# Low halves of the adjacency tiles written in place over seven raw buffers, with another order of units, visits and steps

## The diff under test

Seven buffers `raw` take the place of four, and the six `a_low` halves go: VectorE writes the low half over the raw half that it read. A buffer that held a product unit is then loaded again when TensorE is through with its low matmuls (`pe_half`), no longer when VectorE is through with its subtraction (`dve_half`); VectorE's wait for a free `a_low` half is gone. The choice of buffers counts a product unit as used six units longer. The order of the sweep's units and of the visits is another (the numbers of units and of product-units stay), and so are the offsets of the steps. In the diff the lines of the passes and most of the offsets are left out.

```diff
@@ -16,8 +16,9 @@
 BANK = 512
 CH = GC // BANK
 CB = BANK // P
-RAW = 4
-HIGH, LOW = 6, 6
+RAW = 7
+HIGH = 6
+PRODUCT_LAG = 6
 EPS = 1e-5
...
-SWEEP_ORDER = ("0F 0F 0F 0F 0S 0V 10 0S 0S 0S 0S 0V 0V 0V 0D 1S 10 1V 0D 0S 0V 0S 0D 10 0D 1S 10 20 20 1S 1V 20 30 1S 1S 30 1V 2S 21 1S 20 21 1V 1V 21 2S 1V 30 2V 30 21 31 2V 2S 31 2V 31 32 31 2S 2V 3V 32 3S 32 3S 32 3S")
+SWEEP_ORDER = ("0F 0F 0F 0S 0F 10 0S 0S 0S 0V 0S 0V 0D 1V 0V 0S 10 0D 0S 1S 0V 0V 0D 10 1S 0D 1S 10 20 1V 20 20 30 1S 30 1S 2S 1V 1S 20 1S 21 21 1V 21 2S 30 1V 30 2S 21 31 2V 31 2S 31 31 2V 2S 32 2V 3V 32 3S 32 3S 32 3S")
...
@@ -103,18 +104,20 @@
 
 def slots():
 
-    out, used = [], [-1] * (RAW + HELD)
+    out, used, held_by = [], [-1] * (RAW + HELD), [-1] * HELD
     for unit, (g, j, k, products, sums) in enumerate(LOADS):
         if sums == SUMS_ON["F"]:
             out.append(RAW + k)
         elif sums == "held":
             out.append(out[LOADS.index((g, j, k, [], SUMS_ON["F"]))])
         else:
-            kept = [LOADS[u][4] == SUMS_ON["F"] and u == used[s] for s, u in enumerate(used) if s >= RAW and u >= 0]
-            spare = unit < SWEEP - VU and len(kept) == HELD
+            kept = [u >= 0 and LOADS[u][4] == SUMS_ON["F"] for u in held_by]
+            spare = unit < SWEEP - VU and min(held_by) >= 0
             free = list(range(RAW)) + [RAW + i for i in range(HELD) if spare and not kept[i]]
             out.append(min(free, key=lambda s: used[s]))
-        used[out[-1]] = unit
+        if out[-1] >= RAW:
+            held_by[out[-1] - RAW] = unit
+        used[out[-1]] = unit + (PRODUCT_LAG if products else 0)
     return out
 
 
...
-PROJECT_AT = {L0: 2, L2: 2, L2T: 2, L3: 3}
+PROJECT_AT = {L0: 2, L2: 3, L2T: 1, L3: 4}
-RESIDUAL_AT = {L0: 5, L1: 13, L2: 6, L2T: 6, L3: 6}
-LOW_AT = {L0: 8, L1: 16, L2: 13}
+RESIDUAL_AT = {L0: 5, L1: 11, L2: 6, L2T: 6, L3: 7}
+LOW_AT = {L0: 8, L1: 16, L2: 14}
-PART_SUM_AT = [3, 0, 1, 0, 2, 1, 1, 0, 0, 0, 0]
-PART_HIGH_AT = [1, 1, 3, 2, 4, 4, 2, 2, 2, 3, 3]
-PART_LOW_AT = [2, 2, 2, 1, 0, 3, 2, 2, 2, 3, 3]
+PART_SUM_AT = [3, 1, 1, 0, 3, 1, 2, 0, 0, 0, 1]
+PART_HIGH_AT = [0, 1, 2, 2, 5, 5, 2, 2, 2, 3, 3]
+PART_LOW_AT = [2, 1, 2, 1, 1, 4, 2, 3, 3, 3, 3]
-X_AFTER = (7, 1, 36, 37)
+X_AFTER = (4, 1, 36, 38)
-SPAN = {L0: 4, L1: 11, L2: 4, L2T: 3, L3: 5}
+SPAN = {L0: 3, L1: 10, L2: 4, L2T: 1, L3: 1}
...
@@ -333,12 +336,15 @@
             return ctx.enter_context(nc.semaphore(name))
 
 
-        raw = sb("raw", [P, RAW, JB * GC])
+        with nc.sbuf_tensor("raw", [P, RAW, JB * GC], F32) as raw:
+            pass
+        a_low = sb("a_low", [P, RAW, JB * GC], F32R)
         a_high = sb("a_high", [P, HIGH, GC], F32R)
-        a_low = sb("a_low", [P, LOW, GC], F32R)
 
         x = sb("x", [P, NB, F])
         with nc.sbuf_tensor("held", [P, HELD, JB * GC], F32) as held:
+            pass
+        with nc.sbuf_tensor("held_low", [P, HELD, JB * GC], F32R) as held_low:
             pass
         h_high = [None, sb("h_high1", [P, NB, F], F32R)]
         h_low = [None, sb("h_low1", [P, NB, F], F32R)]
@@ -394,6 +400,11 @@
         def landed_in(unit):
             slot = SLOT[unit]
             return raw[:, slot, :] if slot < RAW else held[:, slot - RAW, :]
+
+        def low_in(unit):
+
+            slot = SLOT[unit]
+            return a_low[:, slot, :] if slot < RAW else held_low[:, slot - RAW, :]
 
         def bank(i):
             return E[:, i, :]
@@ -560,7 +571,7 @@
                 old = last_use_before(unit)
                 if old is not None:
                     if LOADS[old][3]:
-                        sp.wait_ge(dve_half, JB * (SPLIT_NO[old] + 1))
+                        sp.wait_ge(pe_half, JB * (SPLIT_NO[old] + 1))
                     elif LOADS[old][4] == SUMS_ON["S"]:
                         sp.wait_ge(act_summed, same_kind_before(old) + 1)
                     else:
@@ -1057,8 +1068,7 @@
                     for jb in range(JB):
                         h = JB * s + jb
                         dve.wait_ge(act_half, h + 1)
-                        wait(dve, pe_half, h - LOW + 1)
-                        nc.vector.tensor_tensor(a_low[:, h % LOW, :], new[:, bass.ts(jb, GC)],
+                        nc.vector.tensor_tensor(low_in(unit)[:, bass.ts(jb, GC)], new[:, bass.ts(jb, GC)],
                                                 a_high[:, h % HIGH, :].bitcast(F32), ALU.subtract).then_inc(dve_half, 1)
                 elif sums == SUMS_ON["F"]:
                     n = 2 * same_kind_before(unit)
@@ -1208,7 +1218,7 @@
                         for jb in range(JB):
                             b = j * GB + k * JB + jb
                             last = nc.tensor.matmul(acc[:, r.bank, bass.ts(c, BANK)], h_high[LAYER[r.p] % 2][:, b, :],
-                                                    a_low[:, (JB * s + jb) % LOW, bass.ts(c, BANK)],
+                                                    low_in(unit)[:, jb * GC + c * BANK:jb * GC + (c + 1) * BANK],
                                                     start=False, stop=unit == r.last and jb == JB - 1)
                         if c == 0 and r.last == unit and r in HANDED_NO:
                             last.then_inc(first_chunk_closed, 1)
@@ -1249,14 +1259,14 @@
                     if sums == "rows":
                         last_of_row = unit == SHARED[g][-1] and jb == JB - 1
                         for c in range(CH):
-                            last = nc.tensor.matmul(bank(row_bank(g) + c), ones_r[:, :], a_low[:, (JB * s + jb) % LOW, bass.ts(c, BANK)],
+                            last = nc.tensor.matmul(bank(row_bank(g) + c), ones_r[:, :], low_in(unit)[:, jb * GC + c * BANK:jb * GC + (c + 1) * BANK],
                                                     start=False, stop=last_of_row)
                         if last_of_row:
                             last.then_inc(row_done, 1)
                     for r in mine:
                         for c in range(CH):
                             last = nc.tensor.matmul(acc[:, r.bank, bass.ts(c, BANK)],
-                                                    h_high[LAYER[r.p] % 2][:, b, :], a_low[:, (JB * s + jb) % LOW, bass.ts(c, BANK)],
+                                                    h_high[LAYER[r.p] % 2][:, b, :], low_in(unit)[:, jb * GC + c * BANK:jb * GC + (c + 1) * BANK],
                                                     start=False, stop=unit == r.last and jb == JB - 1)
                     last.then_inc(pe_half, 1)
 
```

More of the change, by code:

```diff
@@ L60, in sweep @@
     return out
-PASSES = [[(2, 2, [L0]), (3, 3, [L0]), (2, 3, [L0]), (1, 1, [L0]), (1, 3, [L0, L1]), (1, 2, [L0, L1]), (0, 2, [L0]), (0, 3, [L0, L1]), (0, 1, [L0, L1]), (0, 2, [L1])], [(2, 1, [L1]), (3, 2, [L1]), (0, 0, [L1]), (2, 3, [L1]), (1, 0, [L1]), (1, 1, [L1]), (2, 2, [L1]), (2, 0, [L1, L2]), (3, 0, [L1, L2]), (3, 3, [L1]), (3, 1, [L1, L2])], [(3, 1, [L2T]), (3, 0, [L2T]), (3, 2, [L2T]), (2, 0, [L2T]), (2, 1, [L2T]), (3, 3, [L2T]), (3, 2, [L2]), (3, 3, [L2]), (2, 3, [L2T]), (2, 1, [L2]), (2, 2, [L2T]), (2, 2, [L2]), (2, 3, [L2, L3]), (1, 0, [L2T]), (1, 1, [L2T]), (1, 3, [L2T]), (1, 2, [L2T]), (1, 2, [L2]), (1, 1, [L2]), (1, 2, [L3]), (1, 3, [L2, L3]), (1, 0, [L2]), (0, 0, [L2T]), (0, 1, [L2T]), (0, 2, [L2T]), (0, 3, [L2T]), (0, 2, [L3]), (0, 2, [L2]), (0, 3, [L2]), (0, 1, [L2, L3]), (0, 0, [L2]), (0, 3, [L3])], [(3, 1, [L3]), (1, 1, [L3]), (3, 3, [L3]), (1, 0, [L3]), (3, 0, [L3]), (3, 2, [L3]), (2, 2, [L3]), (0, 0, [L3]), (2, 1, [L3]), (2, 0, [L3])]]
+PASSES = [[(2, 2, [L0]), (3, 3, [L0]), (2, 3, [L0]), (1, 1, [L0]), (1, 3, [L0, L1]), (1, 2, [L0, L1]), (0, 3, [L0, L1]), (0, 2, [L1]), (0, 1, [L0]), (0, 2, [L0]), (0, 1, [L1])], [(2, 3, [L1]), (3, 2, [L1]), (0, 0, [L1]), (2, 1, [L1]), (1, 1, [L1]), (1, 0, [L1]), (2, 2, [L1]), (2, 0, [L1, L2]), (3, 0, [L1, L2]), (3, 3, [L1]), (3, 1, [L1, L2])], [(3, 1, [L2T]), (3, 0, [L2T]), (3, 2, [L2T]), (2, 0, [L2T]), (2, 1, [L2T]), (3, 3, [L2T]), (3, 2, [L2]), (3, 3, [L2]), (2, 3, [L2T]), (2, 2, [L2T]), (2, 2, [L2]), (2, 1, [L2]), (2, 3, [L2, L3]), (1, 2, [L2T]), (1, 1, [L2T]), (1, 3, [L2T]), (1, 0, [L2T]), (1, 1, [L2]), (1, 2, [L2]), (1, 2, [L3]), (1, 3, [L2, L3]), (1, 0, [L2]), (0, 3, [L2T]), (0, 0, [L2T]), (0, 1, [L2T]), (0, 2, [L2T]), (0, 1, [L2, L3]), (0, 2, [L2, L3]), (0, 3, [L2]), (0, 0, [L2]), (0, 3, [L3])], [(3, 3, [L3]), (3, 1, [L3]), (1, 1, [L3]), (1, 0, [L3]), (3, 2, [L3]), (3, 0, [L3]), (2, 2, [L3]), (0, 0, [L3]), (2, 1, [L3]), (2, 0, [L3])]]
 def visits():
@@ L191 @@
 HANDED_NO = {r: n for n, r in enumerate(sorted(HANDED_ON, key=lambda r: (r.last, HANDED_ON[r].p, r.p)) + [LAST_RUN])}
-TURN_AT = {L1: 1, L3: -1}
-PROJECT_AT = {L0: 2, L2: 2, L2T: 2, L3: 3}
-MSG_AT = 2
+TURN_AT = {L1: 0, L3: 0}
+PROJECT_AT = {L0: 2, L2: 3, L2T: 1, L3: 4}
+MSG_AT = 1
 GATES_AT = (3, 6)
@@ L201 @@
 TAKE_AT = 2
[L202 to L206, removed]
```

(32 more changed lines are left out.)

## What the kernel has to compute

```python
h = jnp.maximum(_layernorm(x, axis=-1), 0.0)
x = x + _L0_gnn_ref(h, adj, L0_gnn_W, L0_gnn_b)     # A_norm @ h @ W.T + b, A_norm from row sums of adj + I
h = jnp.maximum(_layernorm(x, axis=-1), 0.0)
x = x + _L1_gnn_ref(h, adj, L1_gnn_W_msg, L1_gnn_b_msg, L1_gnn_W_ih, L1_gnn_W_hh, L1_gnn_b_ih, L1_gnn_b_hh)  # GRU on adj @ h
h = jnp.maximum(_layernorm(x, axis=-1), 0.0)
x = x + _L2_gnn_ref(h, adj, L2_gnn_W_in, L2_gnn_W_out)  # adj / rowsum @ h @ W_in + adj.T / colsum @ h @ W_out
h = jnp.maximum(_layernorm(x, axis=-1), 0.0)
x = x + _L3_gnn_ref(L3_gnn_t, h, adj, L3_gnn_alpha, L3_gnn_W, L3_gnn_b)  # relu((a adj + (1 - a) I) / degree @ h @ W.T + b)
```

## Where the time went without the edit

| | |
|---|---|
| median of 3 runs | 1083.24 us (1081.6 to 1084.01) |
| the profiled execution's own time; its span | 1083.03 us; 1081.2 us |
| TensorE busy | 1030.7 us (95%) |
| VectorE busy; its `a_low` subtractions | 866.6 us (80%); 617.6 us in 530 from `raw` |
| VectorE idle ahead of these, behind TensorE's low matmuls | 67.2 us |
| ScalarE busy | 736.2 us (68%) |
| chain that ended last | TensorE 88%, DMA 7%, ScalarE 2%, VectorE 2% |
| read from HBM | 334.30 MB |
| DMA issue of one `raw` unit to landing, median | 6.6 us |

### Profiler output for the unedited kernel

How to read it: one execution, slowest core, us unless ns; L and a number is a source line. 1 busy time by engine, 2 the same in 40 slices (tenths; PEclk the granted TensorE clock), 3 DMA queues, 4 the chain that set the end, 5 groups by cost and what they waited for, 6 DMA issues and landing times.

```text
span 1081.2 us, 13272 instructions
## 1 busy us (share of the span) xinstructions
PE 1030.7 (95%) x4624; PEld 834.7 (77%) x4624; DVE 866.6 (80%) x1127; ACT 736.2 (68%) x1059; POOL 55.3 (5%) x46
## 2 busy tenths in 40 slices
PE   1499999999999999999999999999999999999997
PEld 1378787888888777687777778888888888888886
DVE  5777887997757888755779889859876988599997
ACT  3778479764545785745567777758766876597774
POOL 0111112010000000000000000000000000000000
PEclk9999999999999999999999999999999999999999
DMA  9999999967565996744658898978997999789994
GB/s 382 422 421 420 421 417 397 351 230 262 209 228 196 350 341 238 273 152 155 228 201 301 321 358 335 361 269 314 361 366 272 348 369 380 273 309 381 344 349 173
DMA packets 47441, 337.25 MB, mean 312 GB/s; under 512 B 5392, under 2 KB 5648, under 8 KB 6928
## 3 DMA queue, kind: packets, MB, share of 16 engines
q1 hardware_dynamic: 47376, 336.42, 81.6%
HBM read 334.30 MB, written 2.10 MB: 311 GB/s over the span
## 4 chain that ended last, share of the span: by engine, by line
PE 88%; DMA 7%; ACT 2%; DVE 2%; issue 1%; SPq 0%; ACTq 0%; DVEq 0%
PE acc L1229 50%; PE acc L1258 25%; DMA raw<-a_rows 4%; PE E L1125 3%; DMA raw<-a_cols 2%; PE acc L1188 1%; PE E L1148 1%; PE E L1145 1%; PE E L1238 1%; PE E L1252 1%; DMA held<-a_rows 1%; DVE rpart L1075 1%; PE acc L1210 1%; PE E L1110 1%; PE E L1152 1%
## 5 line engine op out<-in xcount | busy, mean ns | idle before, releaser
L1061 DVE TENSOR_TENSOR a_low<-raw,a_high 128x1024 fp32r<-128x1024 f32 x530 | 617.6, 1218 | 128.4 <-PE acc L1258 67.2
L757 ACT CAST a_high<-raw 128x1024 fp32r<-128x1024 f32 x402 | 401.9, 1055 | 149.0 <-DMA raw<-a_rows 62.3
L1229 PE MATMUL acc<-a_high,h_high 128*128 128x512 f32 x1252 | 396.6, 398 | 21.5 <-DVE h_low L932 20.1
L1229 PE MATMUL acc<-a_high,h_low 128*128 128x512 f32 x1252 | 389.3, 392 | 0.0
L1258 PE MATMUL acc<-a_low,h_high 128*128 128x512 f32 x1236 | 332.0, 392 | 1.0 <-DVE a_low L1061 1.0
L1229 PEld LDWEIGHTS acc<-a_high,h_high 128*128 128x128 f32 x1252 | 232.3, 189 | 74.7 <-DVE h_low L932 20.6
L1229 PEld LDWEIGHTS acc<-a_high,h_low 128*128 128x128 f32 x1252 | 233.3, 188 | 49.0
L1258 PEld LDWEIGHTS acc<-a_low,h_high 128*128 128x128 f32 x1236 | 231.0, 188 | 51.8 <-DVE a_low L1061 2.9
L755 ACT ACTIVATE a_high<-raw 128x1024 fp32r<-128x1024 f32 x128 | 134.5, 1055 | 51.1 <-issue 27.1
L602 POOL TENSOR_TENSOR rstd<-veps,mhalf 128x8 f32<-128x8 f32 x12 | 27.2, 2266 | 750.7 <-DVE veps L784 750.7
L743 ACT ACTIVATE raw<-raw 128x1024 f32<-128x1024 f32 x38 | 39.9, 1052 | 26.6 <-DMA raw<-a_cols 26.6
(11 more groups left out here) (116 smaller groups left out, 557.6 us busy)
## 6 DMA issues: line engine op xcount, KB each, us to landing
raw<-a_rows SPq DMA_DIRECT2D x201, 1024.0 KB, 6.6
raw<-a_cols SPq DMA_DIRECT2D x91, 1024.0 KB, 6.2
held<-a_rows SPq DMA_DIRECT2D x15, 1024.0 KB, 12.1
held<-a_cols SPq DMA_DIRECT2D x9, 1024.0 KB, 16.3
x<-x_in SPq DMA_DIRECT2D x4, 512.0 KB, 14.0
out<-x SPq DMA_DIRECT2D x3, 512.0 KB, 7.5
par<-params SPq DMA_DIRECT2D x1, 707.5 KB, 14.0
out<-x SPq DMA_DIRECT2D x2, 256.0 KB, 2.0
```

Of the source, the lines that this page charges most:

```text
L757: nc.scalar.copy(target, source).then_inc(act_half, 1)
L1061: nc.vector.tensor_tensor(a_low[:, h % LOW, :], new[:, bass.ts(jb, GC)], a_high[:, h % HIGH, :].bitcast(F32), ALU.subtract).then_inc(dve_h ...
L1229: last = nc.tensor.matmul(acc[:, r.bank, bass.ts(c, BANK)], part[:, b, :], a_high[:, (JB * s + jb) % HIGH, bass.ts(c, BANK)], start=unit = ...
```

## Forecast, written ahead of the run

It took TensorE to bound the kernel, busy for 1030.7 of 1081.2 us, with only its standing still to win. Its sum was 1083.2 - 2.5 (small waits) = about 1080.7 us, between 1072 and 1090.

## On the chip

The kernel needs nearly the same time, 0.24% less.

The kernel after takes 1080.59 us (median of 20 runs, 1078.68 to 1082.57) against 1083.29 us for the kernel before (20 runs beside them, 1080.88 to 1084.93). The ratio is 0.9976, with a 95% interval of 0.9969 to 0.9983: faster by 2.7 us, a quarter of a per cent, but clear of the noise.

What follows compares the result with a forecast made beforehand.

Steps and rivals of the forecast that it cites:

- half of some 7 us: TensorE's small waits, 1.9 us for `ybuf` and 1.9 us for `work` among them: perhaps half of some 7 us comes back.
- The start does not move: Kernel start, up to the first matmul at 41.25 us: the new order moves it by under 1 us, either way.
- The gain is small waits, about 2.5 us: TensorE's small waits, for `ybuf` and `work` among others: a freer VectorE and new offsets take 2.5 us off.
- Seven buffers held to TensorE's end reach no further than four buffers and three units of low halves: Loads into `raw`: the old buffers ran seven units ahead of TensorE; seven held to its end do as well.
- VectorE, freed from 67.2 us of idle time behind TensorE's low matmuls, gives time back: VectorE's subtractions in place: it loses 67.2 us of idle time, which can shrink small waits; TensorE hardly ever awaits `a_low`.
- The new offsets give back small waits: Offsets of the steps: with a freer VectorE they give back perhaps half of some 7 us of small waits.
- The new order of the sweep was taken as neutral: Sweep: the start moves by under 1 us, either way; the sum has no term for the new order.
- The way to slower, buffers held longer starve the end: Near the end, DMA 0.97 busy: delayed reloads, three or four landings of 2.5 us waited for, about 1092 us; slower: chance 0.25.

## Afterwards

### Why the prediction was right on the time and wrong on the cause

The prediction was 1080.7 us, measured were 1080.59 us. That it came so close is luck in part: its main step was wrong, gains and losses that it had no term for nearly cancelled, and its sum takes off 2.5 us where "half of some 7 us" would be 3.5.

- **The start does not move: right.** It said that in both orders four units of ScalarE's sums stand ahead of the first normalisation, so the first matmul would move by under 1 us. It started at 41.31 us for 41.25, and the two first waits are 37.8 us in both kernels.
- **The gain is small waits, about 2.5 us: right in size, with luck.** TensorE's wait for a copy into `ybuf` fell from 1.9 to 0.4 us, those for `work` from 1.9 to 0.8 us. All its waits but the two at the start were 7.2 us before and 5.3 us after, with a new one of 3.1 us among these. That the wait for the copy was followed by 3.4 us at half clock, 1.7 us more lost, was in no term.
- **Seven buffers held to TensorE's end reach no further than four buffers and three units of low halves: wrong, and this was the step that failed.** It counted VectorE as always three units ahead of TensorE. Before, the loads stood seven units ahead of TensorE for 142 of the 720 us from 230 to 950 us; at the two changes of layer, near 360 and 610 us, where VectorE normalises and falls behind, it was four to six. A raw buffer came free only with its subtraction, so the reloads stopped with VectorE: the DMA rate fell to 0 at some 597 and 607 us, ScalarE waited for landings, its copy of the accumulator came late, and TensorE stood for 1.9 us and then ran at half clock for a while. With the buffers changed alone, nothing of the orders, the distance was seven for all but 6 of the 720 us, the kernel took 1081.12 us against 1083.35, and the time that TensorE lost at the second change, beyond the pace of its matmuls, fell from 4.0 to 0.8 us.
- **VectorE, freed from 67.2 us of idle time behind TensorE's low matmuls, gives time back: not borne out.** It waits for these no more, but its idle time ahead of the subtractions from `raw` went from 128.4 to 110.2 us only; most of that is now spent waiting for ScalarE's casts (86.6 us). Nor does the gain hang on it: with the buffers changed alone and VectorE's limit of six halves ahead put back, the kernel took 1080.65 us against 1082.43; most of the gain stays, within the intervals all of it. What counts is what the reload waits for.
- **The new offsets give back small waits: only together with the buffers.** All new orders and offsets on the old buffers took 1085.01 us against 1083.35; the visits and epilogue offsets alone 1083.91 against 1082.43. In both traces TensorE waited over 2 us at the first change of layer, behind late landings. With the buffers, the visits and epilogue offsets cut the loss at that change from 3.2 to 1.3 us.
- **The new order of the sweep was taken as neutral: it likely costs.** With the sweep of before put back into the kernel after, it took 1079.23 us, 1.4 us less. A wait of TensorE for `h_low`, 3.1 us at 128 us, was gone.
- **The way to slower, buffers held longer starve the end: did not come.** DMA was busy 0.94 of the stretch from 972 to 1040 us, for 0.97 before, and TensorE was busy throughout.

The main cause of the 2.7 us, then: reloads of raw buffers wait for TensorE's last use, no longer for VectorE's subtraction, so the loads stay seven units ahead of TensorE where VectorE pauses, and DMA no longer stops. With the order of before this alone is worth 2.2 us (ratio 0.9975, against 0.9976 of the whole change), at the second change of layer. The new visits and their offsets add 1.9 us on top (1079.23 us with the sweep of before, against 1081.12 for the buffers alone), at the first change, and the new sweep takes 1.4 us back. The loss at the second change is not tied to the buffers in every order: with all new orders on the old buffers it was 0.5 us, but 5.0 us were lost at the first, where it was 3.4 before. Late landings are what the buffers remove; the order decides where they reach TensorE.

That a copy waits behind casts that it doesn't need shows in the trace: TensorE waited 1.91 us for the copy of 622.35 us, and ScalarE issued the cast of 620.45 us ahead of it. The Trainium skill, page PSUM — Partial Sum Buffer, section Engine vs sequencer instructions, says that the queues of ScalarE, VectorE and GpSimd are strictly first in, first out; the trace agrees.

### What to carry to other kernels

A landing buffer is better released by the engine that sets the pace than by one in the middle that has other work at stage borders, where memory allows as many buffers: count how many units the loads are ahead of the pacing engine, look for stretches in which the DMA rate falls to zero, and for what the middle engine did just then. Moving the step that waits moved the wait here (1.9 us became 1.4 us at a later step); removing what made the landings late removed it. What an order or an offset is worth depends on the buffers (the new visits gave 1.9 us on seven buffers and nothing on four), so the parts of such a change have to be timed apart and together.

### What the runs showed of the hardware

A short stand of TensorE can cost about double. In the kernel before, after the stand of 1.9 us at 621 us the matmuls went on at a pace of 0.23 us, and from 624.4 us at 0.42 us, with a granted clock of 0.5 (its lower level, 1.2 of 2.4 GHz) for 3.4 us: 1.7 us more lost. In the timeline (the overlapping lengths grow, too):

```profile
624.07 0.39 PE L1188 MATMUL acc<-a_high,h_high 128*128 128x512 f32 x1
624.30 0.52 PE L1188 MATMUL acc<-a_high,h_low 128*128 128x512 f32 x1
624.62 0.63 PE L1188 MATMUL acc<-a_high,h_high 128*128 128x512 f32 x1
625.04 0.63 PE L1188 MATMUL acc<-a_high,h_low 128*128 128x512 f32 x1
```

The Trainium skill, page TensorE: Matmul & The Clock Gate, section What's actually happening, says that the rate is set "based on how busy the PE has been recently"; that agrees with a fall behind a stand. But it doesn't come every time: in the profiled execution with the visits alone the matmuls behind a wait of 2.2 us kept a pace of 0.23 us, at a granted clock of 1.0. In the kernel after, the clock fell at 130.4 us, inside the sweep's stand of 3.1 us, and stayed at half for 6.8 us.

Nor does a fall need a stand. In the sweep of the kernel before, 16 matmuls of one column each took 1.94 us, with no wait ahead of them, and 1.5 us behind them the pace of the large ones fell to 0.43 us, with a granted clock of 0.5 for 3.4 us:

```profile
139.81 1.94 PE L1096 MATMUL E<-ones,work 1*128 1x1 f32 x16
141.68 0.73 PE L1229 MATMUL acc<-a_high,h_high 128*128 128x512 f32 x2
...
143.21 1.05 PE L1229 MATMUL acc<-a_high,h_high 128*128 128x512 f32 x2
```

So executions of one program differ: of the kernel before, on one chip, four with a mean granted clock of 1.0 took 1080.95 us in the mean, six with 0.995 took 1082.91 us, and seven with 0.997 took 1082.88 us. A part of the spread of these runs goes with the clock, and one trace is one draw of it.
